# Moving the first attention layer's query, key and value products of the next image between the score groups and attention blocks of the image in work

## The diff under test

On TensorE the turn of the next image's tokens, its query, its key and its value product move up, each between two score groups or attention blocks. ScalarE follows: the copy of the turned tokens and the biases of queries and keys go between the exponentials of groups 3, 4 and 5, and high_parts comes ahead of the exponentials of groups 6 and 7 and of the copy of the heads; high_parts now waits for all column scores of the image before. VectorE splits queries and keys before it takes the second layer's query maxima and normalises the first layer's heads; before it did so after them. The second layer's query features on TensorE now come behind the last attention block. No work is added or taken away.

```diff
--- before.py
+++ after.py
@@ -828,11 +828,6 @@
                         scale_key_bias()
                 if here[-1]:
                     values(i - 1, 1)
-                    query_max(i - 1, 0)
-                    query_max(i - 1, 1)
-                    split_max(i - 1, 1)
-                if here[0]:
-                    normalise(i, 0)
                 if here[1]:
                     split_high(i + 1, 0)
                     split_middle(i + 1, 0)
@@ -841,6 +836,12 @@
                         round_weights(1)
                         round_weights(2)
                         weights()
+                if here[-1]:
+                    query_max(i - 1, 0)
+                    query_max(i - 1, 1)
+                    split_max(i - 1, 1)
+                if here[0]:
+                    normalise(i, 0)
 
             run_steps(nc.vector, step, 2, 2)
 
@@ -885,6 +886,8 @@
 
             def high_parts(b, L):
                 act.wait_ge(qk_f32[L], b * 4 + 4)
+                if L == 0 and later(b):
+                    act.wait_ge(st_ps, b * GROUPS)
                 a.activation(parts[L][:, 0], qkf[L][:], ACT.Copy).then_inc(high[L], 1)
 
             def max_rows(b, L):
@@ -943,22 +946,26 @@
             def step(i):
                 here = present(i)
                 if here[-1]:
-                    softmax_exp(i - 1, range(0, 6))
+                    softmax_exp(i - 1, range(0, 4))
+                if here[0]:
+                    turned(i, 0)
                 if here[1]:
                     gray_red(i + 1)
-                if here[0]:
-                    turned(i, 0)
-                if here[-1]:
-                    softmax_exp(i - 1, (6, 7))
+                if here[-1]:
+                    softmax_exp(i - 1, (4,))
                 if here[0]:
                     biased(i, 0, 0)
                 if here[-1]:
-                    heads_to_sbuf(i - 1, 0)
+                    softmax_exp(i - 1, (5,))
                 if here[0]:
                     biased(i, 0, 1)
                     high_parts(i, 0)
                     if first(i):
                         clip_exponents()
+                if here[-1]:
+                    softmax_exp(i - 1, (6, 7))
+                if here[-1]:
+                    heads_to_sbuf(i - 1, 0)
                 if here[-2]:
                     max_rows(i - 2, 1)
                 if here[-1]:
@@ -1235,28 +1242,30 @@
                 here = present(i)
                 if here[-1]:
                     column_scores(i, -1, (2, 3))
+                if here[0]:
+                    turn_tokens(i, 0, 0)
+                if here[-1]:
                     attend(i, -1, 0)
                     column_scores(i, -1, (4,))
                 if here[0]:
-                    turn_tokens(i, 0, 0)
+                    queries_keys(i, 0, 0, 0)
                 if here[-1]:
                     column_scores(i, -1, (5,))
                     attend(i, -1, 1)
+                if here[0]:
+                    queries_keys(i, 0, 0, 1)
+                if here[-1]:
                     column_scores(i, -1, (6, 7))
                     attend(i, -1, 2)
                 if here[0]:
-                    queries_keys(i, 0, 0, 0)
+                    value_product(i, 0, 0)
+                if here[-1]:
+                    attend(i, -1, 3)
                 if here[-2]:
                     features(i, -2, 0, 0)
                     features(i, -2, 0, 1)
                 if here[-1]:
-                    attend(i, -1, 3)
-                if here[0]:
-                    queries_keys(i, 0, 0, 1)
-                if here[-1]:
                     turn_heads(i, -1, 0)
-                if here[0]:
-                    value_product(i, 0, 0)
                 if here[-2]:
                     features(i, -2, 1, 0)
                     turn_max(i, -2, 1)
```

## What the kernel has to compute

```python
h = tok(x)                                  # gray, two 3x3 convolutions, sum of magnitudes / 2
# first attention layer
qkv = layernorm(h) @ w_qkv + b_qkv          # q, k, v: 16 heads of 16
attn = softmax(0.25 * q @ k.T)              # per head, 256 x 256
h = h + (attn @ v) @ w_proj + b_proj
h = h + layernorm(h) @ (ternary(w) * scale).T
# second attention layer: exp features (64 per head) of q and k instead of a softmax
h = h + linear_attention(layernorm(h), ...)
h = h + int8_gated_feed_forward(layernorm(h), ...)
```

## Baseline

| | before |
|---|---|
| median of 3 runs | 549.86 us (549.41 to 551.86) |
| profiled execution | 547.12 us, span 545.3 us |
| TensorE matmul busy (PE) | 410.2 us, 75% |
| TensorE weight load busy (PEld) | 288.2 us, 53% |
| VectorE busy (DVE) | 393.1 us, 72% |
| ScalarE busy (ACT) | 242.6 us, 44% |
| GpSimd busy (POOL) | 79.2 us, 15% |
| mean granted TensorE clock | 0.889 of full speed |

### Profiler output for the unedited kernel

How to read it: one execution, slowest core, us unless ns; L and a number is a source line. 1 busy time by engine, 2 the same in 40 slices (tenths; PEclk the granted TensorE clock), 3 DMA queues, 4 the chain that set the end, 5 groups by cost and what they waited for, 6 DMA issues and landing times. The chain is left out here.

```text
span 545.3 us, 9837 instructions
## 1 busy us (share of the span) xinstructions
PE 410.2 (75%) x3740; PEld 288.2 (53%) x3740; DVE 393.1 (72%) x724; ACT 242.6 (44%) x326; POOL 79.2 (15%) x127
## 2 busy tenths in 40 slices
PE   0356596789799699979979979996985845559655
PEld 0144254657577567757757756775754633323243
DVE  1289715857896988889699788868875274279995
ACT  1123072174357338435734733652463403139562
POOL 6000101010101102010111110201010010003326
PEclk9977589899899999989999998997998985669968
DMA  3986107046325605632560570413040040000004
GB/s 110 296 235 125 59 28 196 32 119 162 98 55 144 177 1 118 164 91 65 132 176 0 136 177 2 108 35 96 3 117 3 1 115 3 0 2 0 0 20 135
DMA packets 45089, 48.23 MB, mean 88 GB/s; under 512 B 5634, under 2 KB 38148, under 8 KB 45060
## 3 DMA queue, kind: packets, MB, share of 16 engines
q1 hardware_dynamic: 45060, 47.83, 34.1%
HBM read 18.03 MB, written 4.21 MB: 41 GB/s over the span
## 5 line engine op out<-in xcount | busy, mean ns | idle before, releaser
L687 DVE TENSOR_REDUCE negm<-score 128x4 f32<-128x1024 f32 x64 | 75.8, 1219 | 14.2 <-PE score L1083 13.8
L899 ACT ACTIVATE pt<-score 128x1024 f32<-128x1024 f32 x64 | 62.0, 1026 | 13.6 <-PE score L1113 12.9
L1083 PE MATMUL score<-ks,qs 96*128 96x256 bf16 x256 | 42.6, 310 | 30.4 <-DMA ks<-parts 23.5
L1048 PE MATMUL bank<-xt,wqkv 128*128 128x256 f32 x256 | 62.6, 394 | 1.6 <-ACT xt L870 1.6
L1048 PEld LDWEIGHTS bank<-xt,wqkv 128*128 128x128 f32 x256 | 47.8, 194 | 14.7 <-issue 7.7
L1083 PEld LDWEIGHTS score<-ks,qs 96*128 96x128 bf16 x256 | 24.4, 108 | 46.4 <-DMA ks<-parts 26.7
L517 POOL TENSOR_TENSOR hb<-h,bproj 128x512 f32<-128x512 f32 x16 | 20.3, 1270 | 190.5 <-DVE h L731 131.1
L1113 PE MATMUL score<-qs,ks 99*128 99x256 bf16 x256 | 36.7, 282 | 6.5 <-DMA qs<-mt 5.1
L882 ACT ACTIVATE qkf<-bank,bqk 128x256 f32<-128x256 f32 x64 | 26.7, 467 | 29.5 <-PE bank L1048 29.5
L1026 PE MATMUL heads_out<-columns,wconv 102*32 102x256 f32 x256 | 18.8, 443 | 26.8 <-DMA columns<-padded_gray 26.8
L904 ACT ACTIVATE kp<-kp,small 128x1024 f32<-128x1024 f32 x16 | 18.4, 1149 | 44.3 <-DVE kp L702 44.3
(11 more groups left out here) (162 smaller groups left out, 796.7 us busy)
## 6 DMA issues: line engine op xcount, KB each, us to landing
qks<-parts SPq DMA_DIRECT2D x48, 256.0 KB, 4.3
xin<-in_x SPq DMA_DIRECT2D x8, 768.0 KB, 5.1
columns<-padded_gray SPq DMA_DIRECT2D x24, 256.0 KB
qs<-parts SPq DMA_DIRECT2D x48, 128.0 KB, 2.4
ks<-parts SPq DMA_DIRECT2D x48, 128.0 KB, 2.5
padded_gray<-gpad SPq DMA_DIRECT2D x8, 258.0 KB, 2.5
out_h<-hall SPq DMA_DIRECT2D x8, 256.0 KB, 2.1
wqkv<-in_L_attn_w_qkv SPq DMA_DIRECT2D x1, 768.0 KB, 6.5
```

Source lines behind the costliest of these rows:

```text
L687: v.tensor_reduce(negm[0][:, t, n:n + 4], score[g % 2][:, :, :].rearrange("p a (b s) -> p (a b) s", b=2), AX.X, ALU.max, negate=True).then ...
L899: a.activation(pt[:, g % 4].rearrange("p h t s -> p h (t s)"), score[g % 2][:, :, :], ACT.Exp).then_inc(exp_done, 1)
L1048: last = mm(dst[:, c * S:(c + 1) * S], wqkv[L][:, kc, col:col + P], xt[:, kc, :], start=(kc == 0), stop=(kc == KC - 1))
L1083: last = mm(dst[:, j // 2, (j % 2) * S:(j % 2 + 1) * S], qs0[0:STACK, n, t * P:(t + 1) * P], ks0[0:STACK, n, :], start=True, stop=True)
```

## On the chip

The edit cost 4.3% of the run time.

The changed kernel takes 573.12 us (median of 4, 571.37 to 575.77) where the kernel before took 549.63 us in the same comparison: a ratio of 1.0426, 95% interval 1.0373 to 1.048. It is 23.5 us slower. The profiled execution took 575.77 us, the slowest of the four; that of the kernel before took 547.12 us, so the two traces lie 28.7 us apart (spans of 545.3 and 574.0 us) and not 23.5.

What follows compares the result with a forecast made beforehand. Two chains, queries/keys with their DMA and the previous image's attention up to VectorE's residual, were taken to bound each step. Some 6 full steps at about 3.2 us made 19 us: 568 us, 8 times in 10 between 556 and 577.

Steps and rivals of the forecast that it cites:

- Both chains end at about the same time before: Queries/keys with their DMA, and the previous image's attention up to the residual, both reach the row scores at about the same time.
- high_parts 3.0 us earlier, exponentials 6 and 7 end 5.75 us later, the copy of the heads 4.1 us later: New order walked: high_parts from about 268.1, exponentials end near 271.2 instead of 265.45, copy near 273.5 instead of 269.37.
- The earlier DMA saves nothing: Queries and keys sent earlier win nothing, since PE reaches the row scores only after the projection and the edge convolution.
- The strongest way to the other side: Later heads absorbed and the 2.67 us stacks wait gone in most steps: about 538 us; faster by over 0.5% given 0.10.
- The residual 3.5 us later: VectorE's residual goes from 277.73 to about 281.2, behind the turn of the normalised heads moving from 273.86 to about 277.4.
- Six full steps of 3.2 us each, 19 us: Whole-kernel sum: some 6 full steps lose about 3.2 us each, a little absorbed, making 19 us, about 568 us.
- VectorE's split is out of the way earlier, but it then waits: On VectorE, the split of queries and keys is done earlier, but VectorE then waits; no separate size given.

## Looking back

### Why the prediction was right

The main cause: the key product and high_parts were put in front of the exponentials of groups 6 and 7. Those end 5.60 us later in the step (12.44 us behind the exponentials of group 2 instead of 6.84), and the last attention block, the second layer's query features and the copy of the heads follow them. VectorE, which sets the step, gets its work later: it now waits 4.13 us for high_parts and 2.45 us for the projection, and the residual, behind which everything else of the step follows on VectorE, comes 4.13 us later. With the query, key and high_parts moves alone, and VectorE's order, the value product and the features left as they were, the kernel took 576.17 us against 549.27 us (two runs at 572.3 us, two at 580 to 581); with the query product's move alone it took 554.21 us against 550.92 us. The query product thus costs 3.3 us, and the key product and high_parts together some 20 us or more; what else the change moved adds nothing to that (23.5 us for the whole). The key product and high_parts were not moved one without the other.

Point by point:

- "Both chains end at about the same time before": held. The score maxima mostly start as VectorE gets there, and 0.6 us more work on VectorE behind the residual made 554.19 us of 550.43 us.
- "high_parts 3.0 us earlier, exponentials 6 and 7 end 5.75 us later, the copy of the heads 4.1 us later": measured 2.95, 5.60 and 3.89 us.
- "The earlier DMA saves nothing": held. TensorE's wait of 2.67 us for the stacks is gone, and the row scores still start 1.76 us later, behind the projection and the convolution. The strongest way to the other side, that these 2.67 us are won, thereby fell.
- "The residual 3.5 us later": 4.13 us, and the nearness is in part luck. The turn of the normalised heads was 3.30 us later, close to the forecast; but the projection behind it took 2.73 us instead of 1.97, a term that the sum lacked. While VectorE works through query maxima, their split and the normalisation, TensorE does 0.38 us of work in 2.30 us, and the next 3.70 us run at a granted clock of 0.54. With matmuls repeated in that wait, and nothing else changed, the residual came 1.22 us earlier in the step, and the kernel fell to 565.68 us. Order alone thus made it some 2.9 us later, less than forecast, and the clock added the rest. The Trainium skill, "TensorE: Matmul & The Clock Gate", section "A second HAM failure mode: psum-queue depth-cycling", says of a kernel that cycles through PSUM banks that frequent short idle times between groups of matmuls make the clock swing between its two levels and cost throughput between the bursts; the granted clock of 1.00, then 0.54 and 1.00 again in this step agrees.
- "Six full steps of 3.2 us each, 19 us": the seven distances between the residuals grew by 20.5 us together (326.2 to 346.7 us), four of them by 3.6 to 5.4 us and three by 0.9 to 1.8 us. The first step was taken as free and wasn't: the first residual came at 91.4 to 98.5 us in the eight profiles with the key product moved up and at 87.9 to 92.7 us in the five without. The median came out 5 us above the forecast.
- "VectorE's split is out of the way earlier, but it then waits": held, and the order itself helps a little, if at all. With VectorE's order of before put back, the kernel took 579.61 us against 550.92 us (ratio 1.0496, 1.0422 to 1.0569, against the change's 1.0426, 1.0373 to 1.048).

What the change costs can be parted by the traces, roughly. In five of the seven steps VectorE waits 2.37 to 2.74 us for the projection, and 1.24 us where the projection is at full clock; the excess, 6.3 of the 20.5 us, is the clock's. The other 14 us or so are the order's. Two other measurements fit: with TensorE's wait filled by repeated matmuls the kernel is 7.4 us faster (573.12 to 565.68 us), and with the waits ahead of the projection and of the row scores filled, so that the clock is at 1.00, a full step takes 48.3 to 49.2 us with the change against 45.9 to 46.0 us for the kernel before with the convolution repeated: some 2.8 us a step for order alone, where the forecast had 3.2.

Not tried: high_parts without its wait for the column scores, which would need a second pair of stacks. In the step that was read, high_parts starts 0.11 us behind the key bias, so that wait isn't what holds it.

### What to carry to other kernels

When work of the next image is moved up, follow what is pushed back as far as the engine that sets the step, and price both ends by the same timeline: here 3 us were won on a chain with slack and 5.6 us lost on the chain without. Look, in the profile, at what an engine does just behind each new wait: here TensorE's projection, behind two new waits (1.14 and 0.80 us in the step that was read), was slow in six of eight steps, and whether that costs anything depends on who waits for that group. Filling such a wait with needed work, or even with repeated work, is a cheap test. Putting the step with the long way through other engines (the normalisation) ahead of work that nothing waits for so soon (a second maximum) helped here too: 561.29 us instead of 573.12.

### What the runs showed of the hardware that was not expected

- More work made the kernel faster: 32 extra matmuls a step (0.93 us) lowered it from 573.12 us to 565.68 us. In the step that was read, the matmuls behind them ran at full clock: the turn of the heads took 0.63 us instead of 1.09, the projection 1.97 us instead of 2.73.
- No wait of a single piece was long: 1.14 us and 0.80 us of TensorE's waits, with 0.29 us of matmuls between, came ahead of the granted clock of 0.54. The same two waits in another step of the same trace were followed by a granted clock of 1.00; what decides between the two isn't settled.
- A low clock can also cost both kernels alike: behind the wait in front of or within the row scores it makes VectorE wait 1.0 to 1.9 us in five steps of either. With the convolution repeated ahead of the row scores in the later steps alone, four full steps took 46.0 us each, and the kernel before took 547.3 us against 550.59 us; with it in all steps it took 549.62 us against 549.27 us, and why that gains nothing stays open.
